# First attention pass of a graph network: the narrow one-hot of each group's second matrix item made by ScalarE in place of VectorE

## The chip, the cores and the metric

One core of a Trainium2 chip runs the whole program. The metric is the device time of one execution in microseconds (us).

## The reference

Four graph layers run one after the other over the same 6250 nodes (128 features each) and 100000 edges, given by the lists `src` and `dst`. Ahead of each layer stands a layer norm and a ReLU, and each result is added to x. Only the second layer's attention and the adjacency matrix that all layers share matter here.

```python
def _forward(edge_index, x, ...):                    # second layer, L = 2 blocks
    src = jnp.concatenate([edge_index[0], loops])    # the edges and one loop per node
    dst = jnp.concatenate([edge_index[1], loops])
    for l in range(L):
        ...
        att = jnp.einsum('ehd,ehd->eh', q[dst], k[src]) / scale
        att = jnp.nan_to_num(jnp.clip(att, -50.0, 50.0), ...)
        m = jax.ops.segment_max(att, dst, num_segments=n)
        ex = jnp.exp(att - m[dst])
        s = jax.ops.segment_sum(ex, dst, num_segments=n)
        alpha = ex / (s[dst] + 1e-16)
        msg = (v[src] * alpha[:, :, None]).reshape(-1, D)
        aggr = jax.ops.segment_sum(msg, dst, num_segments=n)
        x = x + (aggr @ Wo[l] + bo[l])
        ...
```

The third and fourth layer (graph convolutions, called conv, gcn1 and gcn2 in the kernel) are sums of neighbours' rows too.

## The kernel before, in words

**Stages, in order of time.** The edges are sorted by node (to about 900 us). Lists of items are worked out from them (to about 1000). Then come a dense stage, the first edge pass `diff`, a dense stage, the attention pass `att0`, a dense stage, the attention pass `att1`, a dense stage, and from about 5118 us three convolutions as products of PE with an adjacency matrix of counts, which is loaded from memory in tiles.

**An edge pass.** The edges lie in 832 steps of 128 edges (one to a partition). Four steps make a group, so a pass has 208 groups; four groups make a block of the loop, of which the first and the last stand outside the hardware loop (`per_group`). In a group GpSimd (POOL) gathers the rows of the source nodes of the four steps (line 793, four indirect DMAs, ring of four groups, each refilled when VectorE has multiplied from it), TensorE (PE) spreads the rows of the target nodes over the edges by a product with a one-hot (line 992), and VectorE (DVE) and ScalarE (ACT) do the arithmetic. In an attention pass DVE multiplies the two (line 1995), sums by head (1998), clips (2001); ACT takes the exponential (1420); DVE multiplies the values by it (2010); PE sums messages by target node with the one-hot (1010); DVE adds the four sums into the accumulator one after the other (1957). DVE also makes the one-hots of a group three ahead (1939), which PE turns (982) and ACT copies out (1394).

**Matrix items.** Beside this, each pass makes a third of the adjacency matrix. An item is one step's edges against one range of 512 target columns: PE multiplies a narrow one-hot (`OHS1`, 128 edges x 128, DVE line 1964) by a wide one (`OHD`, 128 x 512, DVE line 1965), both float16, and adds the product to the sum in one of two PSUM banks (line 1022). ACT then copies the sum, times 0 or 1, into the other bank (line 1407, signal `kept`, for which PE's next item waits) and out to a staging tile (line 1412), and SyncE (SP) stores it. The plan of a pass says how many items the four groups of a block have and how many buffers the one-hots rotate through: (3, 2, 3, 2) and 5 in `diff` and `att0`, (2, 2, 2, 2) and 4 in `att1`. Item numbers are register values, so each one-hot takes its per-edge operand (`LOK` for the narrow, `DREL` for the wide) at an address that DVE's queue works out.

**Order on the engines, written out by hand.** In the body of group g

- DVE: product, sum by head, add 0 of group g-1, clip, one-hots of g+3, add 1, first item of g+1, multiply by the exponentials, adds 2 and 3, the other items of g+1. At the head of each body a register load fetches the tile numbers of the adds (line 482).
- ACT: exponentials (waits for the clipped scores), third item of g-1 if there is one, copy of the turned one-hots of g+2, first and second item of g. So a body holds two or three items on ACT, in turn.
- PE: turning for g+2, first item of g, row expansion of g+1, second item of g, sums of g (waits for the messages and for DVE's adds of g-1), third item of g.

DVE's code for an item, with the wait for a free buffer ahead of it and the signal behind the second:

```python
    def item(i, k, ring):
        ...
        V.tensor_scalar(OHS1[:, k % ring, :], IOTA512[:, 0:P], LOK[:, bass.ds(i, 1)], None, ALU.is_equal)
        V.tensor_scalar(OHD[:, k % ring, :], IOTA512[:, :], DREL[:, bass.ds(i, 1)], None, ALU.is_equal)\
            .then_inc(ad["built"], 1)
```

**Near relative.** In the sort ACT makes some one-hots in two steps (lines 1360 and 1362): the distance |iota - value|, then ReLU of 1 minus it, the second waiting on a semaphore for the first.

Of the kernel before, what the change touches and what calls it, by code (L numbers as in the profile page):

```python
# [21 lines left out]
P = 128  # L22
# [35 lines left out]
SLOTS = 28 * STEPS // PB  # L58
SPARE = NW * P * NT
# [56 lines left out]
def build(nc, a, out, debug=None):  # L116
    with ExitStack() as ctx:
# [100 lines left out]
        assert TG * D <= 2 * W4  # L218
        OHD = ITEM[:, 2 * W4:2 * W4 + 5 * W4 // 2].bitcast(F16).rearrange("p (r w) -> p r w", r=5)
# [184 lines left out]
        for n, events in STAGES.items():  # L404
# [11 lines left out]
        deg_step, deg_sum, deg_tot = sem("deg_step"), sem("deg_sum"), sem("deg_tot")  # L416
        out_done = sem("out_done")
        ad = {k: sem(v) for k, v in dict(
            iotas="adj_iotas", step="adj_steps", row="adj_tile_row", spread="adj_tiles_spread", turned="adj_lists_turned",
            copied="adj_lists_copied", ends="adj_step_ends", endt="adj_step_ends_turned", reach="adj_tiles_reached",  # L420
            reached="adj_tiles_reached_summed", marks="adj_steps_marked", marked="adj_steps_summed", pick="adj_items_marked",
            picked="adj_items_picked", opened="class_banks_opened", built="item_one_hots", summed="item_summed", kept="class_sum_kept",
            out="class_sum_copied", coded="extra_blocks_coded", codet="extra_codes_turned").items()}
# [12 lines left out]
        conv_step = sem("conv_step")  # L436
# [7 lines left out]
        dD_pre = [sem(f"bias_step{l}") for l in range(2)]  # L444
        root_in, root_out = sem("root_operand_ready"), sem("root_ready")
        ind_step = sem("indegree_step")
# [104 lines left out]
        def _(sp):  # L551
# [29 lines left out]
            sp.wait_ge(ids_cleared, 1)  # L581
# [21 lines left out]
            sp.wait_ge(x_pad, 1)  # L603
# [232 lines left out]
        def _(pe):  # L836
# [75 lines left out]
            pe.wait_ge(halves_ready, 1)  # L912
# [9 lines left out]
            ins.then_inc(ad["spread"], 1)  # L922
# [4 lines left out]
            ins.then_inc(ad["turned"], 1)  # L927
# [4 lines left out]
            ins.then_inc(ad["endt"], 1)  # L932
# [10 lines left out]
            over_banks(SUMS, ITEMS, ONES16C, lambda at, top: MARKS[0][:, at:top], True, True).then_inc(ad["reached"], 1)  # L943
# [15 lines left out]
            nc.tensor.matmul(banks[3][0:1, 0:P], CODE1, IDENT[:, :], start=True, stop=True).then_inc(ad["codet"], 1)  # L959
# [11 lines left out]
            def edge_pass(name, o):  # L971
# [46 lines left out]
                def item(i, k, ring):  # L1018

                    pe.wait_ge(ad["built"], i + 1)  # L1020
                    pe.wait_ge(ad["kept"], i + 1 + restarts)
                    nc.tensor.matmul(CLASS_SUM[k % 2], OHS1[:, k % ring, :], OHD[:, k % ring, :], start=False, stop=True,  # L1022
                                     skip_group_check=True).then_inc(ad["summed"], 1)

                def body(it, u):
# [7 lines left out]
                    item(*own[1])  # L1033
# [295 lines left out]
        def _(act):  # L1329
# [44 lines left out]
            act.wait_ge(ad["turned"], 1)  # L1374
# [12 lines left out]
            def edge_pass(name):  # L1387
# [25 lines left out]

                def body(it, u):
# [14 lines left out]
                    for each in items_of(name, it, u)[0:2]:  # L1429
                        item(it, *each)  # L1430

# [6 lines left out]
                ins.then_inc(ad["kept"], 1)  # L1438
                copy(0, 0)
# [146 lines left out]
        def _(dve):  # L1586
            V = nc.vector

# [6 lines left out]
            V.memset(DSTI, NT * P).then_inc(ids_cleared, 1)  # L1595
# [12 lines left out]
            V.tensor_copy(IOTAS16[:, 0:STEPS], IOTAS).then_inc(halves_ready, 1)  # L1608
            dve.wait_ge(halves_ready, 1)
# [169 lines left out]
            V.memset(XA[:, NT - 1, :], 0.0).then_inc(x_pad, 1)  # L1779
# [10 lines left out]
            dve.wait_ge(ad["spread"], 1)  # L1790
# [14 lines left out]
            dve.wait_ge(ad["endt"], 1)  # L1805
# [11 lines left out]
            dve.wait_ge(ad["reached"], 1)  # L1817
# [49 lines left out]
            dve.wait_ge(ad["codet"], 1)  # L1867
# [64 lines left out]
            def edge_pass(name, o):  # L1932
# [26 lines left out]
                def item(i, k, ring):  # L1959
# [4 lines left out]
                    V.tensor_scalar(OHS1[:, k % ring, :], IOTA512[:, 0:P], LOK[:, bass.ds(i, 1)], None, ALU.is_equal)  # L1964
# [3 lines left out]
                def body(it, u):  # L1968
# [25 lines left out]
                    else:  # L1994
# [12 lines left out]
                        for each in ahead[0:1]:  # L2007
                            item(*each)
# [322 lines left out]
```

## Time and profile before

| what | us |
|---|---|
| three executions | 6325.5, 6329.82, 6329.95 |
| their median | 6329.82 |
| the profiled execution | 6329.62 |
| its span, first to last instruction | 6327.8 |
| granted TensorE clock over the span | 0.924 of full speed |

| engine | busy us | share of the span |
|---|---|---|
| PE | 4723.6 | 75% |
| DVE | 4528.7 | 72% |
| ACT | 2970.8 | 47% |
| POOL | 2994.1 | 47% |

The page cuts the span into 40 slices of 158 us; each digit is the busy share of a slice in tenths. Slices 7 to 13 hold `diff`, 16 to 22 `att0`, 25 to 31 `att1`.

```profile
PE   5756755888888756666666666777666789999999
DVE  9989987888888578888888668888888642231131
ACT  2843842777777524666666534555555310000000
POOL 2753752777777204777777205777777210000000
PEclk9989976999999878999999888888999899999999
```

Matmuls are pipelined and their ends are modelled. Times of an engine leave out what its queue does (register work, waits, issuing), which the chain of waits names with a q (DVEq).

### The profile page before, as it was taken

How to read it: one execution, taken by the hardware profiler on the slowest of the kernel's cores; microseconds unless marked ns; L12 is line 12 of the kernel's file. 1: busy time of each engine (PE TensorE's matmuls, PEld its weight loads, DVE VectorE, ACT ScalarE, POOL GpSimd, SP SyncE). 2: the span in 40 equal slices, each digit the busy share in tenths (PEclk: the TensorE clock that was granted, in tenths of full speed). 3: DMA queues.
4: the chain of work that ended last, by engine and by line, in shares of the span. 5: the costliest groups of instructions: out<-in, count | busy, mean ns of one | idle time of the engine just before them, and what ended most of it. 6: DMA issues, size and time to landing. Idle time of an engine off the chain costs nothing.

```text
span 6327.8 us, 124485 instructions
## 1 busy us (share of the span) xinstructions
PE 4723.6 (75%) x28909; PEld 3323.3 (53%) x28910; DVE 4528.7 (72%) x12595; ACT 2970.8 (47%) x5689; POOL 2994.1 (47%) x3016
## 2 busy tenths in 40 slices
PE   5756755888888756666666666777666789999999
PEld 2322323666676645555555555666555544444455
DVE  9989987888888578888888668888888642231131
ACT  2843842777777524666666534555555310000000
POOL 2753752777777204777777205777777210000000
PEclk9989976999999878999999888888999899999999
DMA  2000001444444214555555204555555135555579
GB/s 67 0 3 1 0 23 44 118 117 118 117 118 118 73 35 128 160 159 159 159 159 159 70 22 123 154 152 155 154 154 154 40 141 187 191 174 190 184 251 319
DMA packets 476561, 767.46 MB, mean 121 GB/s; under 512 B 127646, under 2 KB 370782, under 8 KB 476412
## 3 DMA queue, kind: packets, MB, share of 16 engines
q1 hardware_dynamic: 352812, 491.57, 23.3%
q0 software_dynamic: 121344, 273.06, 16.0%
q8 instruction: 88, 1.44, 0.1%
q10 hardware_dynamic: 2256, 0.89, 0.1%
q14 instruction: 61, 0.50, 0.0%
HBM read 543.10 MB, written 220.82 MB: 121 GB/s over the span
## 4 chain that ended last, share of the span: by engine, by line
PE 36%; DVE 28%; issue 15%; POOL 11%; DVEq 4%; ACT 2%; DMA 2%; ACTq 0%; POOLq 0%; SPq 0%
PE PS L1186 15%; POOL placed L752 8%; DVE ACC L1957 5%; DVE SCR L2010 3%; PE PS L1012 3%; POOL ACC L793 3%; DVE SCR L1995 3%; PE PS L905 3%; PE PS L1014 3%; PE PS L992 3%; PE PS L1010 2%; PE PS L1022 2%; DVE ITEM L1965 2%; DVE ACC L1627 2%; ACT PS L1407 2%
## 5 line engine op out<-in xcount | busy, mean ns | idle before, releaser
L793 POOL DMA_INDIRECT ACC<-tab_kv,STAGE x1664 | 1630.0, 980 | 1168.9 <-DMA STAGE<-LISTS 619.8
L1407 ACT ACTIVATE PS<-PS,X 128x512 f32<-128x512 f32 x1456 | 964.6, 662 | 171.2 <-PE PS L1022 95.5
L1022 PE MATMUL PS<-ITEM 128*128 128x512 f16 x1456 | 584.2, 401 | 549.0 <-ACT PS L1407 546.4
L793 POOL DMA_INDIRECT SCR<-tab_h,STAGE x832 | 795.0, 955 | 316.0 <-issue 192.9
L1957 DVE TENSOR_TENSOR ACC<-ACC,PS 128x137 f32 (+1 forms) x2288 | 747.0, 326 | 218.9 <-PE PS L1014 91.0
L992 PE MATMUL PS<-Q,SCR 128*128 x4992 | 727.3, 292 | 76.4 <-issue 72.0
L992 PEld LDWEIGHTS PS<-Q,SCR 128*128 128x128 f32 x4992 | 678.9, 203 | 186.5 <-issue 163.8
L1010 PE MATMUL PS<-SCR 128*128 128x137 f32 x3328 | 572.2, 322 | 202.6 <-DVE ACC L1957 202.4
L752 POOL DMA_INDIRECT placed<-ACC,X x464 | 498.0, 1073 | 394.6 <-DVE X L1681 243.0
L1010 PEld LDWEIGHTS PS<-SCR 128*128 128x128 f32 x3328 | 498.9, 217 | 306.6 <-DVE ACC L1957 288.6
L881 PE MATMUL PS<-Q 128*128 128x416 f16 x2304 | 457.6, 342 | 160.3 <-DVE Q L1717 159.4
L1412 ACT ACTIVATE X<-PS 128x512 f16<-128x512 f32 x936 | 555.5, 593 | 0.0
L1965 DVE TENSOR_SCALAR ITEM<-IOTA,X 128x512 f16<-128x512 f16 x1456 | 529.7, 364 | 0.0
L1717 DVE TENSOR_SCALAR Q<-Y,ACC 128x832 f16<-128x832 f16 x1152 | 513.5, 484 | 2.5 <-PE PS L881 2.5
L1022 PEld LDWEIGHTS PS<-ITEM 128*128 128x128 f16 x1456 | 148.1, 102 | 666.9 <-ACT PS L1407 484.5
L1186 PE MATMUL PS<-ACC,Q 128*64 128x512 f16 (+3 forms) x2380 | 438.3, 368 | 3.5 <-DMA ACC<-adj 3.0
L1420 ACT ACTIVATE SCR<-SCR 128x32 f32<-128x32 f32 x416 | 96.6, 232 | 725.2 <-DVE SCR L2001 725.2
L1939 DVE TENSOR_TENSOR SCR<-IOTA,LISTS 128x512 f32<-128x512 f32 x624 | 427.0, 685 | 0.0
L881 PEld LDWEIGHTS PS<-Q 128*128 128x128 bf16 x2304 | 203.1, 98 | 414.8 <-ACT Q L1362 253.5
L982 PE MATMUL PS<-IDENT,SCR 128*128 128x128 f32 x2496 | 418.4, 295 | 2.6 <-ACT SCR L1394 2.6
L1995 DVE TENSOR_TENSOR SCR<-PS,ACC 128x512 f32<-128x512 f32 x416 | 287.7, 692 | 183.4 <-issue 112.7
L1964 DVE TENSOR_SCALAR ITEM<-IOTA,X 128x128 f16<-128x128 f16 x1456 | 389.2, 267 | 4.6 <-SPq L299 2.6
(390 smaller groups left out, 8657.7 us busy)
## 6 DMA issues: line engine op xcount, KB each, us to landing
ACC<-adj SPq DMA_DIRECT2D x206, 896.0 KB, 4.7
adj<-X SPq DMA_DIRECT2D x936, 128.0 KB
adj<-ITEM SPq DMA_DIRECT2D x520, 128.0 KB
LISTS<-adj SPq DMA_DIRECT2D x67, 896.0 KB, 4.6
ACC<-tab_kv,STAGE POOLq DMA_INDIRECT x1664
SCR<-tab_h,STAGE POOLq DMA_INDIRECT x832
tab_kv<-SCR SPq DMA_DIRECT2D x14, 896.0 KB, 4.1
placed<-ACC,X POOLq DMA_INDIRECT x464, 2.3
```

Source lines behind the costliest of these rows:

```text
L752: nc.gpsimd.indirect_dma_start(placed[o], bass.IndirectOffsetOnAxis(PLACE[:, c:c + 1], 0), CODE[:, c:c + 1], None).then_inc(s["scattered"] ...
L793: nc.gpsimd.indirect_dma_start(G[:, q, j, 0:w], None, table, bass.IndirectOffsetOnAxis(STAGE[:, u, q * S4 + j:q * S4 + j + 1], 0))\
L881: ins = nc.tensor.matmul(SUMS[:, q * 512:q * 512 + w], OHP[:, u, :], OHS[:, u, q * w:(q + 1) * w], start=first and u == 0, stop=last and u ...
L992: ins = nc.tensor.matmul(R[1][:, (u % 2) * 512 + j * P:(u % 2) * 512 + (j + 1) * P], OHT[:, u % 2, j, :], Qf[:, bass.ds(tiles[j] * D, D)], ...
L1010: ins = nc.tensor.matmul(dst, oh, M[:, u % 2, j, :], start=True, stop=True)
L1022: nc.tensor.matmul(CLASS_SUM[k % 2], OHS1[:, k % ring, :], OHD[:, k % ring, :], start=False, stop=True, skip_group_check=True).then_inc(ad ...
L1186: ins = nc.tensor.matmul(sum_bank(k, g)[half:half + w, 0:width(g)], part[:, t, :], TILES4[m % 4][:, j, 0:width(g)], start=t < halves and i ...
L1407: nc.scalar.activation(CLASS_SUM[(k + 1) % 2], CLASS_SUM[k % 2], ACT.Copy, scale=KEEP[:, bass.ds(i, 1)])\
L1412: nc.scalar.activation(STG[k % ring], CLASS_SUM[k % 2], ACT.Copy).then_inc(ad["out"], 1)
L1717: ins = V.tensor_scalar(OHS[:, u, :], IOTAS16[:, 0:STEPS], SPR[:, at], PAYR[:, at], ALU.is_equal, ALU.mult)
L1957: V.tensor_tensor(dst, dst, SUMS[:, at:at + w], ALU.add).then_inc(s["acc"], 1)
L1965: V.tensor_scalar(OHD[:, k % ring, :], IOTA512[:, :], DREL[:, bass.ds(i, 1)], None, ALU.is_equal)\
```

## The change

In `att0` alone, the narrow one-hot of the second item of each group (208 of the 520 in the pass) is made by ACT and not by DVE. ACT makes it in two activations, a distance and a ReLU, the second waiting for the first, at the end of its body of the group before (the first one ahead of the pass), with the per-edge operand `LOK` and a new float16 scratch tile `NEAR`. PE's second item waits for it besides what it waited for. The wide one-hot stays on DVE, with its wait and its signal. All other items and passes stay as they are. Further, some semaphores that are used once are merged: three flags of the start into `prepared`, five steps of the item lists into `ad["lists"]`, and the private chains of five short pieces of DVE code into `once_step`, waited for at the counts that they reach in the same order.

```diff
+LIFT_PASS, LIFT_PLACE = "att0", 1
...
+        NEAR = Xf[:, at + 3 * W4:at + 3 * W4 + P // 2].bitcast(F16)
...
-        edges_in, x_in, w_in, x_pad = sem("edges_in"), sem("x_in"), sem("w_in"), sem("x_pad")
+        edges_in, x_in, w_in = sem("edges_in"), sem("x_in"), sem("w_in")
...
-        ids_cleared, halves_ready = sem("ids_cleared"), sem("half_constants_ready")
+        prepared = sem("vector_prepared")
+        IDS_CLEARED, HALVES_READY, X_PADDED = 1, 2, 3
+        once_step = sem("single_steps")
...
+        LISTS_SPREAD, LISTS_TURNED, LISTS_ENDT, LISTS_REACHED, LISTS_CODET = range(1, 6)
...
@@ TensorE, edge_pass @@
-                def item(i, k, ring):
+                def item(i, k, ring, lifted=None):
 
                     pe.wait_ge(ad["built"], i + 1)
+                    if lifted is not None:
+                        pe.wait_ge(ad["narrow"], lifted + 1)
                     pe.wait_ge(ad["kept"], i + 1 + restarts)
...
-                    item(*own[1])
+                    item(*own[LIFT_PLACE], lifted=gi if name == LIFT_PASS else None)
...
@@ ScalarE, edge_pass @@
+                def lift_narrow(it, u):
+
+                    n = it * 4 + u
+                    i, k, ring = items_of(name, it, u)[LIFT_PLACE]
+                    nc.scalar.activation(NEAR, IOTA[:, :], ACT.Abs, scale=-1.0, bias=LOK[:, bass.ds(i, 1)])\
+                        .then_inc(ad["near"], 1)
+                    act.wait_ge(ad["near"], n + 1)
+                    nc.scalar.activation(OHS1[:, k % ring, :], NEAR, ACT.Relu, scale=-1.0, bias=ONES[:, 0:1])\
+                        .then_inc(ad["narrow"], 1)
...
                     for each in items_of(name, it, u)[0:2]:
                         item(it, *each)
+                    if name == LIFT_PASS and exists(gi + 1):
+                        lift_narrow(it if u < 3 else it + 1, (u + 1) % 4)
...
+                if name == LIFT_PASS:
+                    lift_narrow(0, 0)
                 copy(0, 0)
...
@@ VectorE, edge_pass @@
-                def item(i, k, ring):
+                def item(i, k, ring, lifted=False):
 
                     first = PLAN[name][0] + ring
                     if not isinstance(i, int) or i >= first:
                         dve.wait_ge(ad["summed"], i - (ring - 1))
-                    V.tensor_scalar(OHS1[:, k % ring, :], IOTA512[:, 0:P], LOK[:, bass.ds(i, 1)], None, ALU.is_equal)
+                    if not lifted:
+                        V.tensor_scalar(OHS1[:, k % ring, :], IOTA512[:, 0:P], LOK[:, bass.ds(i, 1)], None, ALU.is_equal)
                     V.tensor_scalar(OHD[:, k % ring, :], IOTA512[:, :], DREL[:, bass.ds(i, 1)], None, ALU.is_equal)\
                         .then_inc(ad["built"], 1)
...
-                        for each in ahead[1:]:
-                            item(*each)
+                        for n, each in enumerate(ahead[1:]):
+                            item(*each, lifted=name == LIFT_PASS and n == 0)
...
-            c = Chain(dve, deg_step, 100)
-            c.turn(0)
+            c = once
```

## Rows read from the trace of the kernel before

**Rows 1.** Busy time by window, first product to last: `att0`, then `att1`.

```profile
core 0: us, PE busy (x) PEld busy (x) DVE busy (x) ACT busy (x) POOL busy (x), PEclk, DMA share, GB/s
2442.40:3550.70 1108.30, 765.24 (x4633) 612.20 (x4634) 975.43 (x2891) 736.64 (x1447) 805.72 (x821) 0.92 0.55 159
3855.20:4916.90 1061.70, 741.04 (x4536) 626.75 (x4537) 925.29 (x2685) 619.68 (x1241) 808.13 (x827) 0.90 0.53 154
```

**Rows 2.** Instructions by line, ns min/median/max, first and last start: `att0`, then `att1`.

```profile
L1995 DVE TENSOR_TENSOR SCR<-PS,ACC x208: 672/692/693, 2442.4 to 3550.7; 128x512 f32<-128x512 f32 x104
L793 POOL DMA_INDIRECT ACC<-tab_kv,STAGE x832: 940/946/1636, 2428.1 to 3539.7; - x167
...
L1995 DVE TENSOR_TENSOR SCR<-PS,ACC x208: 684/692/693, 3855.2 to 4916.9; 128x512 f32<-128x512 f32 x104
L793 POOL DMA_INDIRECT ACC<-tab_kv,STAGE x832: 942/946/1662, 3848.5 to 4914.0; - x167
```

**Rows 3.** Order of time on DVE in `att0`: start us, us, [idle before].

```profile
2711.89 0.69 DVE L2010 TENSOR_TENSOR SCR<-ACC,SCR 128x512 f32<-128x512 f32 x1
...
2713.14 0.29 DVE L1964 TENSOR_SCALAR ITEM<-IOTA,X 128x128 f16<-128x128 f16 x1
2713.30 0.35 DVE L1965 TENSOR_SCALAR ITEM<-IOTA,X 128x512 f16<-128x512 f16 x1
2713.92 0.69 DVE L1995 TENSOR_TENSOR SCR<-PS,ACC 128x512 f32<-128x512 f32 x1 [0.27 <-issue]
```

**Rows 4.** The chain that ended last, two stretches of `att0`: start us, us, what.

```profile
2705.74 0.06 DVEq L1964
...
2705.87 0.06 DVEq L1965
...
2713.15 0.16 DVE ITEM L1964
2713.31 0.34 DVE ITEM L1965
2713.65 0.08 DVEq L482
...
2713.76 0.04 DVEq L90
2713.80 0.05 issue
2713.85 0.02 DVEq L90
```

**Rows 5.** The narrow one-hot in `att0`, by line: busy us, mean ns.

```profile
L1964 DVE TENSOR_SCALAR ITEM<-IOTA,X 128x128 f16<-128x128 f16 x517 | 136.2, 263 | 1.7 <-issue 0.3
```

**Rows 6.** Waits in `att0`: us in total, times, longest.

```profile
ACT SCR L1420 <- DVE SCR L2001: 321.1, 208, 12.2
...
DVE ACC L1957 <- PE PS L1010: 21.8, 35, 2.4
```

**Rows 7.** PE's sum matmuls in `att0`: duration ns min/median/max.

```profile
L1010 PE MATMUL PS<-SCR x1664: 277/280/597, 2445.9 to 3555.8; 128*128 128x137 f32 x185
```

**Rows 8.** ACT's two activations of a one-hot in the sort, and the idle time between.

```profile
L1360 ACT ACTIVATE SCR<-SCR,ACC x576: 384/388/403, 118.2 to 866.7; 128x128 f16<-128x128 f16 x192
...
L1362 ACT ACTIVATE Q<-SCR,ACC x576: 492/493/496, 118.6 to 867.3; 128x128 bf16<-128x128 f16 x192
...
  ACT SCR L1360: 96.5, 568
```

**Rows 9.** Order of time on ACT in `att0`, two exponentials one group apart.

```profile
2710.78 0.23 ACT L1420 ACTIVATE SCR<-SCR 128x32 f32<-128x32 f32 x1 [0.74 <-DVE SCR L2001]
...
2715.66 0.23 ACT L1420 ACTIVATE SCR<-SCR 128x32 f32<-128x32 f32 x1 [1.68 <-DVE SCR L2001]
```

**Rows 10.** ACT's groups by line in the convolutions, 5097 to 6103 us.

```profile
L1554 ACT ACTIVATE SCR<-PS 128x512 f32<-128x512 f32 (+1 forms) x13 | 7.4, 572 | 66.0 <-PE PS L1264 66.0
L1550 ACT ACTIVATE SD<-MV,EPS 128x4 f32<-128x4 f32 (+1 forms) x13 | 3.9, 297 | 396.4 <-DVE MV L2252 396.4
L1345 ACT ACT_TABLE_LOAD x1 | 1.3, 1283 | 0.0
```

More of the change, by code:

```diff
@@ L415, in build @@
         dD, dE = [dense["d0"], dense["d1"]], [dense["e0"], dense["e1"]]
-        deg_step, deg_sum, deg_tot = sem("deg_step"), sem("deg_sum"), sem("deg_tot")
+        deg_sum, deg_tot = sem("deg_sum"), sem("deg_tot")
         out_done = sem("out_done")
         ad = {k: sem(v) for k, v in dict(
-            iotas="adj_iotas", step="adj_steps", row="adj_tile_row", spread="adj_tiles_spread", turned="adj_lists_turned",
-            copied="adj_lists_copied", ends="adj_step_ends", endt="adj_step_ends_turned", reach="adj_tiles_reached",
-            reached="adj_tiles_reached_summed", marks="adj_steps_marked", marked="adj_steps_summed", pick="adj_items_marked",
+            iotas="adj_iotas", step="adj_steps", row="adj_tile_row", lists="adj_list_products",
+            copied="adj_lists_copied", ends="adj_step_ends", reach="adj_tiles_reached", marks="adj_steps_marked", marked="adj_steps_summed", pick="adj_items_marked",
             picked="adj_items_picked", opened="class_banks_opened", built="item_one_hots", summed="item_summed", kept="class_sum_kept",
-            out="class_sum_copied", coded="extra_blocks_coded", codet="extra_codes_turned").items()}
+            out="class_sum_copied", near="item_distance", narrow="item_narrow_lifted", coded="extra_blocks_coded").items()}
+        LISTS_SPREAD, LISTS_TURNED, LISTS_ENDT, LISTS_REACHED, LISTS_CODET = range(1, 6)
         rows_split, split_step = sem("conv_rows_split"), sem("conv_split_step")
@@ L1587, in _ @@
             V = nc.vector
+            once = Chain(dve, once_step, 0)
+            once.turn(0)
             def copied(dst, src):
@@ L2012, in body @@
                         sums(2, 3)
-                        for each in ahead[1:]:
-                            item(*each)
-                for each in items_of(name, 0, 0):
-                    item(*each)
+                        for n, each in enumerate(ahead[1:]):
+                            item(*each, lifted=name == LIFT_PASS and n == 0)
+                for n, each in enumerate(items_of(name, 0, 0)):
+                    item(*each, lifted=name == LIFT_PASS and n == LIFT_PLACE)
                 if kind == "att":
@@ L2142, in _ @@
                 if l == 0:
-                    c = Chain(dve, ind_step, 5)
-                    c.turn(0)
+                    c = once
                     c.link(V.tensor_copy(IND, accv[L1W][:, :, D + HEADS]))
@@ L2200, in _ @@
                 end_phase(dve, "dve")
-            c = Chain(dve, conv_step, 1000)
-            c.turn(0)
+            c = once
             c.link(V.tensor_copy(IDENT16, IDENT[:, :]))
```

42 lines of the change are left out of this document (20 added, 22 removed).

## The prediction

> **What bounds the kernel now.** I read the slices of the page first, then the windows of the three edge passes, then inside the first attention pass the sources, the waits, the order of time on VectorE (DVE) and the chain that ended last.
>
> The change touches only the first attention pass, besides names of semaphores. From the first group's product to the last one's it lasts 1108.3 us for 207 steps, 5.35 us a group [rows 1, 2]. DVE is busy for 975.4 us of it (88%), ScalarE (ACT) for 736.6, TensorE (PE) for 765.2, GpSimd (POOL) for 805.7 [rows 1]. POOL's share misleads: its gathers are counted at 0.98 us each (805.7 / 821) and leave 0.3 us between them that no engine counts. In the second attention pass, with two items a group instead of two and a half, its 832 gathers run from 3848.5 to 4914.0, 1.28 us each, and the groups come every 1061.7 / 207 = 5.13 us [rows 2]. There POOL is the pace (DVE then waits for gathered rows). In the first pass the same gathers take 1111.6 us, 1.34 us each, and it is POOL that is held back. So DVE sets the pace of the first pass, and 5.13 us a group is the floor that POOL leaves under it: 46.6 us below today.
>
> Inside a group DVE's time is a string of short instructions. The reader should look at starts, not durations, as neighbours overlap: the second narrow one-hot begins at 2713.14 and its wide partner at 2713.30, so 0.25 us of narrow work takes 0.16 us of the string [rows 3]. The chain names the narrow for the same 0.16 us, then the wide for 0.34, and then a piece of DVE's queue, the register load of the tile numbers, before the next group's product [rows 4]. In this group the engine sits idle for 0.27 us ahead of that product [rows 3]: there the queue ends last, not the engine. In the queue a narrow one-hot has a slot of its own too, for the addresses: from 2705.74 to 2705.87, 0.13 us [rows 4].
>
> **The change part by part.**
>
> *Taken from DVE.* In each of the 208 groups of this pass one narrow one-hot goes, the second item's, after the last two adds of the group. Where the engine ends last that is worth 0.16 us, where the queue does 0.13. The wait for a free slot of the ring moves to the wide one-hot behind it and costs nothing new. I take 0.14, as the idle 0.27 puts the shown group nearer to the queue's price: 208 x 0.14 = 29.1 us. For the ends I keep 0.13 (27.0) and the mean narrow of 0.263 us [rows 5], as if nothing overlapped (54.7, which POOL's floor cuts to 46.6).
>
> *Given back to PE.* In 35 groups DVE waited for PE's sums of the group before, 21.8 us in all [rows 6]. There an earlier DVE only waits longer: 35 x 0.14 = 4.9 us less. Remaining: 24.2 us. What is late next is that same wait. It is made by the chain from the exponentials over ACT's class sum, PE's item, the row expansion and the sums; and the granted clock of this pass is 0.92 of full speed [rows 1], so PE spends some of it at the lower of its two levels (1.2 of 2.4 GHz), where eight sum matmuls take up to twice as long (one took 597 ns at most against a median of 280 [rows 7]).
>
> *Put on ACT.* Two activations of 128x128 a group, the second waiting for the first. Nothing in this pass is like them; the nearest rows are the sort's: 388 ns for the distance, 493 for the lift (it has two per-row operands, the new one has one), and 96.5 / 568 = 0.17 us idle between the two [rows 8]. So 0.95 us a group with the second at 0.39, and 1.05 at most. ACT then is busy for 736.6 / 207 + 0.78 = 4.3 us of 5.2. The pair stands at the end of ACT's body, ahead of the wait for the next group's scores. That wait is 321.1 us in 208 [rows 6], 12.2 of them once at the start, else 1.5 us on average: 0.74 after a group with three items' worth of ACT work and 1.68 after one with two [rows 9]. So behind a two-item body the pair is hidden; behind a three-item one it makes the exponential late by 0.95 - 0.74 = 0.2 us, 0.35 with DVE 0.14 earlier. Who waits for that is DVE's multiply by the exponentials: it starts at 2711.89 [rows 3] when they end at 2711.01 [rows 9], 0.88 us of cover. Cost on the path: nothing. Without the cover it would be the lateness, group by group. ACT's two class-sum activations behind it run as late, by 0.35, and catch up in the next body. The first pair, ahead of the pass, lies in the 12 us in which ACT waits at the start.
>
> *The wait added on PE.* PE's second item also waits for the lift, made one body before, so long done. Its queue work is not shown; the nearest is a pair of such pieces in DVE's queue, 0.04 + 0.05 + 0.02 = 0.11 us [rows 4]. Behind it are the sums. Between nothing and 0.11 us in the 35 groups that wait for PE (3.9 us), I take nothing, since the item's operands are asked for while eight expansion matmuls run.
>
> *No more on other queues.* SP and POOL issue the same DMAs in the same order. POOL follows DVE's multiply and has 5.35 - 5.13 = 0.22 us a group to give, more than the 0.14 asked.
>
> *Merged semaphores.* One-time semaphores become counts of a few shared ones, raised in the same order by the same engines, one instruction each as before: nothing, and at most a microsecond either way.
>
> **Sum.** The profiled execution took 6329.6 us (span 6327.8 and 1.8 around it), 0.2 under the median of the three. 6329.6 - 24.2 = 6305.4, so 6305.
>
> A rule of the Trainium skill speaks against the change: the page ScalarE: Activation LUTs, section Rules for kernel authors, wants relu and additions on VectorE, not ScalarE. This trace agrees on the price of the work (0.263 us on DVE, two of 0.39 on ACT) and the sum by the rule is the fourth rival's. What decides is whose time is on the path.
>
> **The rivals.** About 0.2% (12.7 us) is what a measurement of this kernel can tell from no change.
>
> 1. *PE takes the place of the narrow* (0.18). For it: the waits for PE are there already, and where a group leaves a third item ACT takes it ahead of everything else, and PE's items come after it. If all 104 groups of that kind wait for PE, only the other 104 gain: 14.6 us, less 3.9 for PE's added wait: 6329.6 - 10.7 = 6319. Against it: DVE waited for PE in only 35 groups of 208.
>
> 2. *The exponential comes too late* (0.09; this is the slower side). Place: the multiply behind the exponential, after three-item bodies. It decides once the pair makes ACT later than 0.74 + 0.88 = 1.6 us. When PE's clock is low, ACT waits longer for PE's items and has less to spare. If 104 groups lose 0.4 us, a little more than the lateness I expect, on top of an exhausted cover: +41.6 - 24.2 = +17: 6347. Against it: ACT idles at the scores in all 208 groups.
>
> 3. *The activations need another function table* (0.01). The pass alternates with Exp. One load is 1283 ns [rows 10]; two a group are 208 x 2 x 1.283 = 534 us: 6329.6 + 534 - 24 = 6839. Against it: behind the one load ahead of the conv stage, Sqrt and Relu activations of lines 1550 and 1554 alternate 13 times with no further load [rows 10], so Relu comes along with another function.
> The Trainium skill, page ScalarE: Activation LUTs, section Table sets: the hidden batching unit, says that cheap functions such as relu and abs are in every set, exp's too; that Abs sits with Exp no row here shows.
>
> 4. *ACT's pair is all on the path* (0.02): 208 x (0.95 - 0.14) = +168: 6498. It would need ACT to have no idle time, and it has 1.5 us a group.
>
> **How the numbers follow.** The forecast has 0.70. The range reaches down to POOL's floor, 6329.6 - 46.6 = 6283, and up to no change, 6330: it takes in rival 1 and all bounds of the terms, and leaves out rivals 2 to 4 and the few cases outside the ends. Faster by over 0.2%: the forecast and a little of rival 1, 0.72. Within 0.2%: most of rival 1 and the forecast's weakest cases, 0.16. Slower: rivals 2 to 4, 0.12.
>
> **What would show it.** Right: in the pass, groups every 5.22 to 5.25 us, the narrow line 312 times instead of 520 (the trace has 517 in the window), the wide one as before; two new ACT rows of 208, each near 0.39 us; ACT's wait for the scores down from 1.5 to about 0.6 us a group; DVE's multiply with no wait for ACT; PE's waits a little up; the other stages as they are. Wrong: a wait of DVE for the exponentials, a sum of waits for PE much above 35 x 0.62 us, table loads inside the pass, or POOL's gathers at 1.28 us each with a group at 5.13, which would say that the narrow was worth more than 0.2 us.

## The result and the profile after

| | us |
|---|---|
| before, median of 4 executions (6325.50 to 6329.95) | 6327.85 |
| after, median of 4 executions (6266.79 to 6276.60) | 6268.40 |
| ratio after / before, with its 95% interval | 0.9909 (0.9892 to 0.9926) |
| predicted | 6305, range 6283 to 6330 |

The change makes the kernel faster by 59 us, more than the 24 predicted and outside the range. A second set of four executions (e9 below) gave 0.9917 (0.99 to 0.9933), 6273.63.

The profiled execution of after took 6266.79 us, its span is 6264.9 (before: 6329.62 and 6327.8) and its granted clock 0.935 (before 0.924). Busy time by window, first product to last, `att0` and `att1`, as in [rows 1]:

```profile
core 0: us, PE busy (x) PEld busy (x) DVE busy (x) ACT busy (x) POOL busy (x), PEclk, DMA share, GB/s
2438.70:3495.10 1056.40, 718.52 (x4633) 557.32 (x4634) 947.09 (x2685) 871.66 (x1859) 800.60 (x821) 0.97 0.57 167
3799.50:4858.90 1059.40, 721.12 (x4538) 603.56 (x4538) 929.58 (x2686) 622.16 (x1241) 805.75 (x827) 0.92 0.52 154
```

The first pass is 51.9 us shorter (1108.3 to 1056.4), the second 2.3. The pass's granted clock rose from 0.92 to 0.97. What lies outside the first pass is 11 us shorter in this one profile (5219.5 to 5208.5), but in the other profiled kernels with a changed first pass it lies between 5213.4 and 5223.1, and in the same kernel once more (e9) it is 5217.2, so I read it as variation from run to run, and look for the gain inside the pass.

Instructions by line in the first pass of after (ns min/median/max, first and last start), as in [rows 2]; the third row is the register load at the head of DVE's body, a piece of its queue:

```profile
L2016 DVE TENSOR_TENSOR SCR<-PS,ACC x208: 682/692/693, 2438.7 to 3495.1; 128x512 f32<-128x512 f32 x104
L795 POOL DMA_INDIRECT ACC<-tab_kv,STAGE x832: 942/946/1676, 2423.8 to 3488.2; - x167
L484 DVEq TENSOR_LOAD <-LISTS x208: 339/344/506, 2440.6 to 3498.1; - x104
```

Its twin in before is this:

```profile
L482 DVEq TENSOR_LOAD <-LISTS x208: 339/346/671, 2444.4 to 3553.8; - x104
```

Groups now come every 1056.4 / 207 = 5.10 us, where 5.22 to 5.25 were predicted. The gathers are (3488.2 - 2423.8) / 831 = 1.281 us apart, not 1.34. And the longest register load fell from 671 to 506 ns, with the same median.

By line, in the window from 2424 to 3505 us (busy us, mean ns, idle before), after:

```profile
L1986 DVE TENSOR_SCALAR ITEM<-IOTA,X 128x512 f16<-128x512 f16 x517 | 197.6, 382 | 0.0
L1985 DVE TENSOR_SCALAR ITEM<-IOTA,X 128x128 f16<-128x128 f16 x310 | 84.6, 273 | 0.0
L1425 ACT ACTIVATE ITEM<-X,ONES 128x128 f16<-128x128 f16 x208 | 83.6, 402 | 6.7
L1422 ACT ACTIVATE X<-IOTA,X 128x128 f16<-128x128 f32 x208 | 83.3, 401 | 0.0
```

The narrow one-hot stands there 310 times instead of 517, and ACT has its two new rows of 208, 0.40 us each. Waits of the same window (us in total, times, longest):

```profile
POOL ACC L795 <- issue: 227.3, 746, 0.3
ACT SCR L1434 <- DVE SCR L2022: 141.4, 154, 12.1
POOL ACC L795 <- DVE SCR L2032: 25.9, 85, 0.3
...
DVE ACC L1977 <- PE PS L1012: 8.7, 17, 2.3
```

ACT's wait for the scores fell from [rows 6] to 141.4 us. DVE's wait for PE's sums **fell** from 21.8 us in 35 to 8.7 in 17, where the prediction had it grow. DVE waits for gathered rows once, at the start, and never for an exponential.

**Where the 51.9 us are.** I cut each group at three starts on DVE, product, add 0 and multiply, and took the mean over groups 4 to 199 (us; the four bodies of a block one by one in brackets):

| | before | after | difference |
|---|---|---|---|
| product to add 0 (a late PE shows here) | 1.434 | 1.364 | -0.070 |
| add 0 to multiply | 1.534 | 1.530 | -0.004 |
| multiply to next product (string and queue) | 2.406 (2.29 2.39 2.00 2.94) | 2.233 (2.04 2.24 1.85 2.80) | -0.173 |

The last stretch is where the narrow was. In the second to fourth body it is shorter by 0.147 on average, in the first by 0.25. The first body is also where before had slow register loads: 22 of 49 there took over 0.45 us, none in the others, and the stretch with a slow one lasts 2.43 us, with a fast one 2.17. After has none of them there. Taken between bodies with fast loads alone, the narrow is worth 0.143 us a group, 29.7 us; the slow loads are the other 0.03, 6.2 us; and the sums that come earlier are 0.070 x 207 = 14.5 us.

The last of these is the clock. Call a group touched when PE's clock stands at 1.2 GHz for over 0.3 us between 1.5 us before the product and add 0. In the untouched groups the piece from product to add 0 is 1.33 us in both kernels (150 of the 196 in before, 181 in after, none of them longer); in the touched ones it is 1.78 us on average in both (46 and 15). The piece itself did not change; 31 groups fewer paid 0.45 us, 14 us.

The same body as [rows 3] in the order of time, after:

```profile
2717.27 0.68 DVE L2032 TENSOR_TENSOR SCR<-ACC,SCR 128x512 f32<-128x512 f32 x1
2717.87 0.73 DVE L1977 TENSOR_TENSOR ACC<-ACC,PS 128x137 f32 x2
2718.52 0.55 DVE L1986 TENSOR_SCALAR ITEM<-IOTA,X 128x512 f16<-128x512 f16 x1
2719.12 0.69 DVE L2016 TENSOR_TENSOR SCR<-PS,ACC 128x512 f32<-128x512 f32 x1
```

From multiply to product it is 1.85 us, before 2713.92 - 2711.89 = 2.03. The wide one-hot fills more time than before (0.55 against 0.35): a duration on DVE grew where the time shrank, so only starts can be compared.

### The profile page after: what moved, and what is told of

It reads as the page before. It is cut to its first block, busy times and chain, and to the rows that moved or that the text cites. A ratio compares the mean times of both kernels' runs of the same rounds, so it can differ in the third digit from the quotient of the medians.

```text
span 6264.9 us, 124993 instructions
## 1 busy us (share of the span) xinstructions
PE 4652.2 (74%) x28909; PEld 3243.5 (52%) x28910; DVE 4503.1 (72%) x12387; ACT 3109.8 (50%) x6105; POOL 2985.6 (48%) x3016
## 4 chain that ended last, share of the span: by engine, by line
PE 35%; DVE 31%; issue 16%; POOL 9%; DVEq 5%; ACT 2%; DMA 2%; ACTq 0%; POOLq 0%; SPq 0%
PE PS L1190 15%; POOL placed L754 8%; DVE ACC L1977 6%; DVE SCR L2032 4%; DVE SCR L2016 4%; PE PS L1014 3%; PE PS L907 3%; PE PS L1016 3%; DVE ITEM L1986 2%; PE PS L994 2%; DVE ACC L1647 2%; DVE ITEM L1985 2%; PE PS L1012 2%; PE PS L1026 1%; PE PS L1205 1%
## 5 line engine op out<-in xcount | busy, mean ns | idle before, releaser
L1026 PE MATMUL PS<-ITEM 128*128 128x512 f16 x1456 | 571.3, 392 | 556.5 <-ACT PS L1411 552.7
L994 PE MATMUL PS<-Q,SCR 128*128 x4992 | 707.9, 286 | 82.4 <-issue 75.4
L994 PEld LDWEIGHTS PS<-Q,SCR 128*128 128x128 f32 x4992 | 648.8, 197 | 201.8 <-issue 183.7
L1012 PE MATMUL PS<-SCR 128*128 128x137 f32 x3328 | 538.6, 308 | 201.6 <-DVE ACC L1977 201.6
L1012 PEld LDWEIGHTS PS<-SCR 128*128 128x128 f32 x3328 | 466.9, 206 | 305.3 <-DVE ACC L1977 290.2
L1986 DVE TENSOR_SCALAR ITEM<-IOTA,X 128x512 f16<-128x512 f16 x1456 | 546.6, 375 | 0.0
L984 PE MATMUL PS<-IDENT,SCR 128*128 128x128 f32 x2496 | 401.6, 287 | 3.3 <-ACT SCR L1398 3.3
L1398 ACT ACTIVATE SCR<-PS 128x512 f32<-128x512 f32 x624 | 370.9, 594 | 17.3 <-PE PS L984 15.2
L1014 PE MATMUL PS<-SCR 128*128 128x128 f32 x1664 | 331.9, 281 | 54.1 <-DVE ACC L1974 54.1
```

Source lines behind the costliest of these rows:

```text
L994: ins = nc.tensor.matmul(R[1][:, (u % 2) * 512 + j * P:(u % 2) * 512 + (j + 1) * P], OHT[:, u % 2, j, :], Qf[:, bass.ds(tiles[j] * D, D)], ...
L1012: ins = nc.tensor.matmul(dst, oh, M[:, u % 2, j, :], start=True, stop=True)
```

## The experiments

The theory after the result was that the gain is the narrow's slot in DVE's string plus something that came with it (TensorE's clock, and with it the waits for PE). Its rivals were that part of the gain has nothing to do with DVE (the merged semaphores and the layout of the code, ACT's pair), that the narrow's whole engine time counts, or that the clock alone does it. "Low-clock stretches" below are those that start between the first and the last product of the first pass and in which the clock record of the trace shows half of full speed (1.2 GHz): 49 in before, 167 us in all, 15 and 51 us in after. Ahead of the first eight of each, PE had stood idle in one piece for 0.8 to 2.1 us; pieces of that length stand in the rest of the pass too, so they alone do not mark where the clock falls. Two profiled kernels with the first pass as in before, e1 and e6, have 46 each.

**e1: the merged semaphores alone.**

```diff
-LIFT_PASS, LIFT_PLACE = "att0", 1
+LIFT_PASS, LIFT_PLACE = None, 1
```

> The changed kernel with no narrow one-hot lifted in any pass: the merged semaphores alone. Theory S (the string of DVE, with the clock following it) expects the time of before, within 5 us, and low-clock stretches in the first attention pass as before (49 of them, 167 us). Rival C (part of the gain comes with the new program as such: 11 us of the 63 lie outside the pass, and slow register loads fell in the second attention pass too, where nothing changed) expects 6310 to 6320.

6326.03 against 6326.97, ratio 1.0 (0.999 to 1.0009); pass 1107.8, 46 low-clock stretches, waits for PE 21.9 us in 34. The merges cost and gain nothing.

**e2: the narrow left out**, and neither the pair on ACT nor the wait on PE.

```diff
-                    item(*own[LIFT_PLACE], lifted=gi if name == LIFT_PASS else None)
+                    item(*own[LIFT_PLACE])
...
-                    if name == LIFT_PASS and exists(gi + 1):
-                        lift_narrow(it if u < 3 else it + 1, (u + 1) % 4)
```

> The narrow one-hot of each group's second item in the first attention pass is made by nobody (the matrix items of that pass use what lies in the tile, so the layers behind get another matrix), ACT has no pair and PE no added wait. Theory S expects the gain of the changed kernel, 6260 to 6275, since ACT's pair costs nothing and the shorter DVE string is the whole cause, clock included. Rival A (ACT's pair shifts its class sums and so PE's pauses, and that raised the clock) expects about 6300: the string's 29 us and no more. If the pair costs something on the path, this kernel is faster than the changed one by that.

6275.67, ratio 0.9918 (0.9902 to 0.9935), pass 1057.2. After's pass is 1056.4 with all the work done: ACT's pair and PE's wait are free, and everything gained comes from what DVE no longer does.

**e3: the pair on ACT into a tile that nobody reads, DVE makes all narrows.**

```diff
-                    nc.scalar.activation(OHS1[:, k % ring, :], NEAR, ACT.Relu, scale=-1.0, bias=ONES[:, 0:1])\
+                    nc.scalar.activation(ASIDE, NEAR, ACT.Relu, scale=-1.0, bias=ONES[:, 0:1])\
```

> The changed kernel with DVE making every narrow one-hot again and ACT making its pair into a spare tile besides, PE waiting for it. Theory S expects the time of before within 10 us and low-clock stretches as before. Rival A expects the clock of the first attention pass up from 0.92 to about 0.97 and DVE's waits for PE down, 6295 to 6315. A cost of the pair would show as more than 6335.

6332.32, ratio 1.0006 (0.9996 to 1.0016), pass 1112.6, 47 low-clock stretches. The pair alone does not keep the clock up, and what it costs is within the interval; the pass of the profile is 4 us longer than before's, with 36 slow register loads in place of 24.

**e4: before, with 11 idle matmuls in a block of four groups of `att0`**, to take the low clock away and nothing else: three ahead of the first item in every other body, three or two ahead of the second item in the others.

```diff
+                def fill(n):
+
+                    for _ in range(n if name == "att0" else 0):
+                        nc.tensor.matmul(banks[6], ONES16C, IOTA512[:, :], start=True, stop=True)
...
+                    if u % 2:
+                        fill(3)
...
+                    if u % 2 == 0:
+                        fill(3 if u == 0 else 2)
```

> The kernel before, with two or three idle 128x512 float16 matmuls a group put into the pauses in which PE waits for ACT in the first attention pass, so that PE pauses less. If low-clock stretches cost DVE its waits for PE (21.8 us in before, after eight slow sum matmuls), the clock of the pass rises to 0.97 or more, those waits fall below 8 us, and the time falls by 10 to 20 us to about 6313. If the waits have another cause, time stays within 5 us, or rises as the added matmuls get in the way.

6304.90, ratio 0.9966 (0.9952 to 0.998). The pass by window, and DVE's wait for the sums in it:

```profile
2440.40:3528.70 1088.30, 827.49 (x5210) 591.57 (x5210) 971.87 (x2893) 737.09 (x1448) 807.30 (x820) 0.99 0.55 162
```

```profile
DVE ACC L1966 <- PE PS L1010: 6.7, 7, 2.0
```

PE has 577 matmul records more and the pass is 20 us shorter: the clock is 0.99, 5 low-clock stretches are left, waits for PE fall to 6.7 us and product to add 0 to 1.346 us, while multiply to product stays at 2.402. Only 4 groups are touched. So some 20 us of before are the price of the low clock alone (46 touched groups at 0.45 us are 20 too), paid in the wait that the prediction expected to grow, and after has got 14.5 of them back.

**e5: the narrow twice on DVE**, the extra one into a spare tile.

```diff
+                    if twice:
+                        V.tensor_scalar(ASIDE, IOTA512[:, 0:P], LOK[:, bass.ds(i, 1)], None, ALU.is_equal)
```

> The kernel before, with one more narrow one-hot a group on DVE in the first attention pass, of the second item and into a spare tile. Theory S (0.14 us of string a narrow, with PE's low-clock stretches growing or shrinking with the length of the group) expects 29 us for the string, groups 0.14 us longer from the multiply to the next product, and more low-clock stretches than the 49 of before: 6355 to 6375. Rival L (low-clock stretches and slow register loads depend on how the engines' phases happen to lie, not on length) expects 29 us of string and the other two terms anywhere.

6327.75 against 6325.64, ratio 1.0004 (0.9994 to 1.0013). DVE in the body of [rows 3]:

```profile
2721.09 0.68 DVE L2013 TENSOR_TENSOR SCR<-ACC,SCR 128x512 f32<-128x512 f32 x1
2721.69 0.73 DVE L1958 TENSOR_TENSOR ACC<-ACC,PS 128x137 f32 x2
2722.34 0.29 DVE L1966 TENSOR_SCALAR X<-IOTA,X 128x128 f16<-128x128 f16 x1
2722.51 0.25 DVE L1967 TENSOR_SCALAR ITEM<-IOTA,X 128x128 f16<-128x128 f16 x1
2722.67 0.34 DVE L1968 TENSOR_SCALAR ITEM<-IOTA,X 128x512 f16<-128x512 f16 x1
2723.18 0.69 DVE L1998 TENSOR_TENSOR SCR<-PS,ACC 128x512 f32<-128x512 f32 x1 [0.16 <-issue]
```

Read the last bracket: the extra narrow took 0.17 us of the engine (2722.34 to 2722.51), and the idle time ahead of the product went from 0.27 to 0.16. The extra narrow has the same operand address as its twin, and the two share what the queue works out. DVE's register instructions for an address (DVEq, FUSED_REGOPS, inside the hardware loop) are counted by line: 200 with the extra narrow, 300 with the others, together the 500 of before, while the narrows themselves went from 517 to 724.

```profile
L1966 DVEq FUSED_REGOPS  x200: 57/57/57, 2462.7 to 3533.7; - x100
L1967 DVEq FUSED_REGOPS  x300: 57/57/64, 2460.7 to 3534.1; - x150
```

So this is engine time with no address work, and the 29 us that were expected of it did not come: it is nearly free. The 2 us are a balance, though. The stretch from multiply to product grew by 0.04, 0.09 and 0.03 us in the second to fourth body and fell by 0.14 in the first, where the slow register loads went from 24 to 12 while 18 appeared in the third.

**e12: the reverse.** DVE makes the narrow as before, but from a fixed column, so that the queue has no address to work out. The operand is not the item's, so the counts of these items are left wrong; the time of the work is the same.

```diff
-                    V.tensor_scalar(OHS1[:, k % ring, :], IOTA512[:, 0:P], LOK[:, bass.ds(i, 1)], None, ALU.is_equal)
+                    V.tensor_scalar(OHS1[:, k % ring, :], IOTA512[:, 0:P],
+                                    LOK[:, 0:1] if fixed else LOK[:, bass.ds(i, 1)], None, ALU.is_equal)
```

> The kernel before, in which DVE still makes the narrow one-hot of the second item in the first attention pass, but from a fixed column of its operand, so that the queue works out no address for it (the matrix is another). Theory Q (the queue's address slot of 0.13 us is what the narrow costs; the added narrow of e5_twice, which brought engine work and no address, cost 2 us) expects most of the change's gain, 6270 to 6290. Theory E (the engine's 0.16 us is what it costs) expects the time of before, within 5 us.

6279.79 against 6325.87, ratio 0.9925 (0.9908 to 0.9941). The same body:

```profile
2726.25 0.68 DVE L2011 TENSOR_TENSOR SCR<-ACC,SCR 128x512 f32<-128x512 f32 x1
2726.85 0.73 DVE L1957 TENSOR_TENSOR ACC<-ACC,PS 128x137 f32 x2
2727.50 0.30 DVE L1964 TENSOR_SCALAR ITEM<-IOTA,X 128x128 f16<-128x128 f16 x1
2727.66 0.35 DVE L1966 TENSOR_SCALAR ITEM<-IOTA,X 128x512 f16<-128x512 f16 x1
2728.14 0.69 DVE L1996 TENSOR_TENSOR SCR<-PS,ACC 128x512 f32<-128x512 f32 x1
```

The narrow is there, 0.16 us of the string, and its line still has 517 instructions, with 300 address computations in the queue where before has 500:

```profile
L1964 DVE TENSOR_SCALAR ITEM<-IOTA,X x517: 233/248/490, 2445.5 to 3508.5; 128x128 f16<-128x128 f16 x173
L1964 DVEq FUSED_REGOPS  x300: 57/57/64, 2464.6 to 3494.6; - x150
```

Multiply to product takes 1.89 us, nearly after's 1.85. One slot of address work, with all of the engine's work left in place, is 46 us of the 52 to 59, the clock's share included (15 low-clock stretches). With fast loads alone the stretch is on average 0.115 us shorter than in before and 0.03 longer than in after.

That 0.03 is the queue's too. These are medians over the second, third and fourth body, in us after the multiply:

| | register load starts | next product starts |
|---|---|---|
| before | 1.803, 1.454, 2.347 | 2.335, 1.996, 2.938 |
| after | 1.673, 1.324, 2.210 | 2.206, 1.855, 2.802 |
| e12 | 1.703, 1.353, 2.246 | 2.238, 1.883, 2.836 |
| e5 | 1.837, 1.487, 2.380 | 2.370, 2.027, 2.972 |

In these bodies the product follows the start of the queue's register load by 0.53, 0.53 to 0.54 and 0.59 us in all four kernels, whatever the engine had to do. Address work moves the load by 0.10 us, and each instruction that the queue hands to the engine, with or without an address of its own (e12 against after, e5 against before), by 0.03. (The first body is left aside: its loads are slow in places, and in after the product follows 0.64 us behind the load, so something else ends last there.)

**e13: an extra wide one-hot**, 128 x 512, as e5 but with 0.27 us more of the string.

```diff
+                    if twice:
+                        V.tensor_scalar(ASIDE, IOTA512[:, :], DREL[:, bass.ds(i, 1)], None, ALU.is_equal)
```

> The kernel before with one more wide one-hot a group on DVE in the first attention pass, into a spare tile and at the address of its twin, so that the engine has 0.25 us more and the queue nothing. Theory Q says the queue ends the string in two-item bodies with 0.27 us of engine idle to spare and in three-item bodies with about 0.1, so 0.25 us costs about 0.1 a group on average, 20 us: near 6345, with segments from multiply to next product up by 0.0 to 0.1 in the first and third body and by 0.15 in the others. If the clock follows the length of the group, low-clock stretches come to 55 or more and the segment from product to first add grows; if not, they stay near 49. Theory E expects 0.25 x 207 = 52 us, 6378.

6337.13 against 6327.95, ratio 1.0017 (1.0007 to 1.0026). 9 us, where 20 were expected and 208 x 0.27 would be 56: the engine's idle time takes most of it. The register load starts 0.03 to 0.04 us later, as in e5 (1.84, 1.49, 2.38 in the second to fourth body), and the product follows it by 0.56 and 0.58 us in the second and third body, not 0.53 and 0.54: there the engine has begun to end last. The low-clock stretches are no more than in before (46).

**e14: e13 with the idle matmuls of e4.**

> e13_wide_more with the idle matmuls of e4_fill in PE's pauses. They hold the clock up, so DVE's waits for PE go: if these waits are the same 20 us at every length of the group, it is 20 to 24 us under e13_wide_more; if longer groups make more of them, more than that; if the longer string of DVE hides them, less than 15.

6319.41, ratio 0.999 (0.998 to 0.9999), 5 low-clock stretches: 17.7 us under e13, between the 20 to 24 and the under 15 of the two expectations, and a little less than the 22 that e4 is under before.

**e10 and e11: left out in one body of the block only**, the first or the third (52 narrows each).

```diff
+                            item(*each, lifted=name == LIFT_PASS and n == 0 and u == 0)
```

> The narrow one-hot of the second item left out in one group of four only, the one that DVE builds in the first body of a block (52 times; nobody makes it, so the matrix is another). The slow register loads of the kernel before stand in that body alone. Theory S expects 52 x 0.13 = 7 us of string, up to 7 us from slow loads that go, and some of PE's waits: 6306 to 6318. If slow loads have nothing to do with where the load stands, 24 of them remain and it is 6318 or more.

> As e10_first_body, but for the group that DVE builds in the third body of a block. Theory S expects 52 x 0.13 = 7 us of string, the slow loads of the first body as before, and a little from the clock: 6312 to 6320.

e10: 6311.69 against 6325.87, ratio 0.9978 (0.9969 to 0.9988), 14.2 us. e11: 6319.42, ratio 0.9989 (0.9979 to 0.9998), 6.5 us. A quarter of 29.7 is 7.4, which is e11 within its interval. In e10 it comes with 2 slow register loads instead of 24; e11 keeps 27. So the slow loads belong to the first body as it stood. The two differ by 7.7 us between the medians and by 7.8 between the passes of their profiles (1091.1 and 1098.9). The first body of e10 became 0.25 us shorter and the third of e11 0.15, which over 52 blocks is 5 us for the slow loads; some 3 us more lie in the second body, which neither edit touched (2.36 and 2.42 us). Low-clock stretches fall to 40 and 37, but waits for PE stay at 20.7 and 20.2 us: two single bodies together give 21 us, all four (e2) 51.

**e6: the change in `att1` and not in `att0`.**

```diff
-LIFT_PASS, LIFT_PLACE = "att0", 1
+LIFT_PASS, LIFT_PLACE = "att1", 1
```

> The change made in the second attention pass in place of the first. There POOL sets the pace (its gathers 1.28 us apart). Theory S with POOL's pace as a floor expects the time of before within 5 us, the string from multiply to product no faster as seen by the groups, and DVE waiting for gathered rows longer. If POOL is no floor it expects a gain of 25 us or more, to about 6300.

6327.95, ratio 1.0003 (0.9993 to 1.0012). The second pass by window:

```profile
3856.80:4919.20 1062.40, 769.94 (x4539) 649.81 (x4538) 893.64 (x2478) 762.34 (x1655) 808.76 (x827) 0.87 0.52 154
```

DVE has 31.7 us less to do than in [rows 1] and the pass takes as long, 5.13 us a group: POOL's gathers are the floor there. DVE's wait for gathered rows in that pass is 125.8 us in 185 groups, in before 44.7 in 70. The clock is the lowest seen, 0.87.

**e7: after with the idle matmuls of e4; e8: e2 with a second narrow left out**, the first item's.

```diff
-                            item(*each)
+                            item(*each, lifted=name == LIFT_PASS)
```

> The changed kernel with the idle matmuls in PE's pauses of the first attention pass. Theory S with POOL's floor expects little, 0 to 5 us under the changed kernel's 6268, since POOL's gathers there already follow each other at 1.281 us and the lead is nearly used up; the 22 us that the same matmuls gave the kernel before and the change's gain do not add. If both gains added it would be 6246.

> As e2_left_out, with the narrow one-hot of each group's first item left out as well (two a group made by nobody, so the matrix is another). Theory S with POOL's floor expects almost nothing beyond e2_left_out, 6268 to 6276: DVE's string is 0.17 us shorter a group but waits for gathered rows. Without a floor it expects another 35 us, 6240.

e7: 6271.43, ratio 0.9912 (0.9895 to 0.9928), the same as after. e8: 6284.89, ratio 0.9934 (0.9917 to 0.995), not faster than e2 with less work in it, and 9 us above the end of what was expected (6276). The waits of DVE in `att0`, e7 and then e8:

```profile
DVE SCR L2025 <- DMA ACC<-tab_kv,STAGE: 84.2, 134, 14.1
DVE ACC L1986 <- PE PS L1012: 3.2, 2, 2.2
```

```profile
DVE SCR L2012 <- DMA ACC<-tab_kv,STAGE: 75.3, 121, 13.8
DVE ACC L1973 <- PE PS L1012: 17.8, 25, 3.3
```

In both DVE now waits for gathered rows, 134 and 121 times, where after does so once. That is POOL's floor, reached from two sides: what is freed on PE or DVE beyond after turns into this wait. The floor is not a fixed number: the gathers stand 1.302 us apart in e7's profile and 1.297 in e8's, against 1.281 in after's. The profiled execution of e7, 6287.28, was the slowest of its four. Why the gathers stand further apart there than in after is open; 0.016 us more between 832 of them are 13 us, about what e8 lies above the expected 6268 to 6276.

**e9: after once more**, on the chip of e10 to e12.

> The changed kernel once more, unchanged, on the chip of the three kernels beside it. It came to 6268 where the kernel with the narrow left out altogether came to 6276. If the pair on ACT is free and the difference is between chips and executions, it comes to 6265 to 6280; low-clock stretches in the first attention pass under 30.

6273.63, ratio 0.9917 (0.99 to 0.9933); pass 1057.7, 4 slow loads, 17 low-clock stretches. The decomposition repeats.

## Why the prediction was too small, point by point

- **What bounds the pass: DVE, not its busy share.** Right. The prediction left open whether the engine or the queue ends last behind the adds (0.16 or 0.13 us a narrow). e5, e12 and e13 settle it for the queue: 0.17 us more on the engine cost 2 us in the whole, 0.27 us cost 9 us, and the address work alone is 46 us.
- **Taken from DVE: 29.1 us at 0.14 us a narrow.** Right in size: 0.143 us, 29.7 us, from the stretches with fast loads.
- **Given back to PE: -4.9 us.** Wrong in sign; this step failed first. An earlier DVE did not wait longer for PE: the wait fell by 13 us and product to add 0 by 14.5 us. The prediction saw that PE spends part of the pass at 1.2 GHz, and took it as a risk of waits that stays. e4 shows it as a price that can be given back, some 20 us. With 15 low-clock stretches in place of 49, most of it was. That this is what brought the wait down in after is shown by the groups themselves: 1.33 us where the clock was full and 1.78 where it was not, in both kernels, with 15 touched groups in place of 46.
- **Register loads.** Not in the prediction. The load of [rows 4] stood there as a piece of the queue, but without a length and with no term in the sum; 24 of its 208 took up to 671 ns in before. They are worth 6 us in after and some 5 in e10.
- **POOL's floor, 46.6 us under before.** It was set too high, and it made the low end of the range. The prediction carried the second pass's period over, 5.13 us a group. But in the first pass POOL starts earlier: its first gather is 14.9 us ahead of the first product (2423.8 and 2438.7), in the second pass 6.7 us [rows 2]. The pass can be shorter by what of that head start it uses up: gathers 1.281 apart, the last one 6.9 us ahead of the last product, 1064.4 + 6.9 - 14.9 = 1056.4. After's groups come every 5.10 us with DVE waiting for rows only once, at the start, below what was called the floor. Gathers 1.28 us apart were named as a sign that the narrow was worth more than 0.2 us; they came, 1.281, with the narrow at 0.143, as the clock and the register loads brought the rest.
- **ACT's pair, hidden.** Right: 0.40 us each, 0.83 for the two in the rows below (0.95 taken), ACT's wait down to (141.4 - 12.1) / 208 = 0.62 us a group (0.6 expected), no wait of the multiply. e2 measures it at nothing. It was tight where it was said to be: after a three-item body the exponential follows the pair with no idle time,

```profile
2715.51 0.40 ACT L1422 ACTIVATE X<-IOTA,X 128x128 f16<-128x128 f32 x1
2715.94 0.40 ACT L1425 ACTIVATE ITEM<-X,ONES 128x128 f16<-128x128 f16 x1
2716.25 0.21 ACT L1434 ACTIVATE SCR<-SCR 128x32 f32<-128x32 f32 x1
...
2719.26 0.40 ACT L1422 ACTIVATE X<-IOTA,X 128x128 f16<-128x128 f32 x1
2719.70 0.40 ACT L1425 ACTIVATE ITEM<-X,ONES 128x128 f16<-128x128 f16 x1
2720.86 0.23 ACT L1434 ACTIVATE SCR<-SCR 128x32 f32<-128x32 f32 x1 [0.77 <-DVE SCR L2022]
```

  the first of these at 2716.25, 0.13 us after the clip had ended (2715.95 + 0.17), the second with 0.77 us idle before it. The multiply came at 2717.27, 0.8 us after the first exponential's end. The Trainium skill, page ScalarE: Activation LUTs, section What ACT_TABLE_LOAD costs, puts an activation with a per-row bias at some 280 ns + 0.833 ns an element. For 128 elements that is an estimate of 387 ns; the rows here have 401 and 402.
- **PE's added wait and the merged semaphores, nothing each.** Right for both (e2, e1).
- **The rivals.** Rival 1, PE taking the narrow's place, had the right engine in view and the wrong direction: PE's waits did not take the narrow's place, they shrank. Rivals 2 and 4 are excluded by e2 and by ACT's waits. Rival 3: ACT's lines in the pass hold its activations and not one table load, so the distance shares its table with the exponential. By the section Table sets: the hidden batching unit of the same page of the Trainium skill, abs and relu are in every set; for the set in use here this trace agrees. The rule for relu in its section Rules for kernel authors would have kept the work on DVE; here the 0.80 us on ACT cost nothing and the 0.26 on DVE cost 0.14 of every group.
- **The sum.** 29.7 (string) + 6.2 (slow loads) + 14.5 (sums earlier) + 0.8 (add 0 to multiply) = 51.2, of 51.9 us in the pass. The prediction had the first term alone, less 4.9. The rest up to the median's 59 lies within what the time outside the pass varies by from run to run.

**What stays open.** Why so many low-clock stretches go when every body gets shorter: with groups every 5.27 to 5.38 us there were 37 to 54 of them, with 5.10 to 5.15 us 15 to 19, whether ACT's pair was there (after, e9) or not (e2, e12); e8, whose DVE waits for rows at 5.15 us, had 26. e3 excludes the pair as the cause. A string shorter in one body (e10, e11) took 6 to 12 stretches away but next to nothing of the waits, and a longer one (e5 54, e13 46) hardly added any, so the number does not follow DVE's work evenly. And why the register load is slow in one body and not in another: e12 has 17 slow ones, in the second body, e5 18 in the third and 12 in the first. That it hangs on where the load falls in time is argued, not shown.

## What to carry to other kernels

Where an engine's string of short instructions sets the pace, price each by its slot in the string and ask whether the engine or its queue ends last; an instruction with an address from a register can cost its queue slot even where the engine has time, and e12 says that a fixed address would be worth nearly as much as moving the work (46 us of 52 to 59), where the operand can be laid out so. Where the pace-setting engine waits for TensorE and the granted clock is under 1, treat the low clock as a price that a change of rhythm can give back: a few idle matmuls, as in e4, measure what is at stake before the change is made. And take the floor of the next engine from its own spacing and its head start in that stage, not from the period of another stage.

## What the runs showed of the hardware

- DVE took an extra 128x128 float16 one-hot a group, 0.17 us between starts, for 2 us in the whole (ratio 1.0004, 0.9994 to 1.0013), while one slot of address work in its queue a group is worth 46 us over 208 groups, 0.22 us each with what follows from it and 0.115 by itself (e12). Handing one more instruction to the engine moved the queue by 0.03 us (e5, e12, e13).
- The same load of tile numbers into registers took 346 ns in the median and over 450, up to 671, in 24 of 208; a slow one lengthened its body by 0.26 us (2.43 and 2.17 us from multiply to product).
- The piece from DVE's product to add 0 took 1.33 us at full clock and 1.78 on average where PE was at 1.2 GHz, in before and in after.
- 11 more matmuls in each block of four groups, 572 in all, made the kernel 22 us faster (e4).
- The gathers of one pass stood 1.281, 1.297 and 1.302 us apart in three kernels in which POOL was at or near its limit, with medians of 946 to 949 ns each.
